# Early norms inside the pair units, earlier gates and routing, and band strips with the heads innermost

**Profile.** One profiled execution on the slowest core, in us unless ns is written; L12 is line 12 of the kernel. 1 busy time (PEld: TensorE's weight loads), 2 busy tenths in 40 slices (PEclk: granted clock), 3 DMA queues, 4 the chain that ended last, 5 costly groups with the idle time before them and its releaser, 6 DMA issues.

```text
span 1543.9 us, 23675 instructions
## 1 busy us (share of the span) xinstructions
PE 1078.8 (70%) x8994; PEld 538.0 (35%) x8995; DVE 1107.0 (72%) x1729; ACT 1080.5 (70%) x511; POOL 1058.8 (69%) x293
## 2 busy tenths in 40 slices
PE   5149943666768787877876886877787775168974
PEld 4126632111323323323322432332332344146653
DVE  7514457777897897987989789789798876325534
ACT  1014412999999989989999999998999961023431
POOL 0443312999899889979989989978998930612342
PEclk9999975999999889999999999989999996579987
DMA  9111151000353236037036134323604735941132
GB/s 317 36 46 51 50 204 57 1 0 0 108 75 93 73 67 136 1 110 140 26 110 110 56 110 74 92 72 68 136 1 116 159 116 172 140 98 32 42 96 87
DMA packets 131750, 134.24 MB, mean 87 GB/s; under 512 B 74553, under 2 KB 110786, under 8 KB 130370
## 3 DMA queue, kind: packets, MB, share of 16 engines
q1 hardware_dynamic: 126786, 122.83, 32.7%
q0 software_dynamic: 4864, 10.00, 2.2%
HBM read 76.36 MB, written 56.44 MB: 86 GB/s over the span
## 4 chain that ended last, share of the span: by engine, by line
POOL 42%; PE 19%; ACT 14%; issue 11%; DVE 10%; DMA 3%; SPq 1%; DVEq 0%; POOLq 0%; ACTq 0%
POOL A L539 39%; ACT A L601 6%; ACT A L607 6%; PE CT L1136 6%; PE ACC L1157 4%; POOL sorted_tokens L513 2%; PE ACC L1150 2%; DVE LT L745 1%; DMA band<-R 1%; DVE A L905 1%; DVE X L876 1%; PE ACC L1200 1%; DVE A L719 1%; PE MX L1251 1%; DVE RD L975 1%
## 5 line engine op out<-in xcount | busy, mean ns | idle before, releaser
L539 POOL TENSOR_TENSOR A<-DPAD 128x4092 f32<-128x4092 f32 (+5 forms) x96 | 691.9, 7228 | 71.1 <-PE ACC L1200 70.7
L1200 PE MATMUL ACC<-A,WSEL 128*32 128x512 f32 (+15 forms) x4032 | 505.2, 617 | 184.4 <-ACT A L601 154.8
L905 DVE SCALAR_TENSOR_TENSOR A<-SPAD,PCOL,CT 128x1022 f32<-128x1022 f32 (+15 forms) x504 | 596.9, 1246 | 47.6 <-PE ACC L1200 47.4
L601 ACT ACTIVATE A<-A,BDMG 128x3072 f32<-128x3072 f32 (+15 forms) x128 | 456.2, 3564 | 19.4 <-POOL A L539 18.8
L607 ACT ACTIVATE A<-A 128x3072 f32<-128x3072 f32 (+15 forms) x128 | 444.4, 3472 | 23.2 <-DVE A L905 23.2
L1200 PEld LDWEIGHTS ACC<-A,WSEL 128*32 128x32 f32 x4032 | 114.8, 112 | 461.4 <-issue 217.2
L539 POOL TENSOR_TENSOR A<-DPAD,DNOW 128x3072 f32<-128x3072 f32 (+3 forms) x32 | 218.4, 6825 | 58.9 <-DVE DPAD L889 50.2
L576 ACT ACTIVATE A<-A 128x512 f32<-128x512 f32 x88 | 55.4, 630 | 284.7 <-DVE A L862 284.7
L522 POOL DMA_INDIRECT expert_outputs<-A x88 | 85.3, 970 | 209.0 <-DVE A L869 203.3
L513 POOL DMA_INDIRECT sorted_tokens<-LT,A x64 | 62.3, 974 | 95.8 <-DVE A L828 76.9
L857 DVE TENSOR_SCALAR A<-ACC,COLS 128x128 f32<-128x128 f32 x48 | 16.8, 351 | 85.3 <-PE ACC L1143 80.7
(11 more groups left out here) (178 smaller groups left out, 1241.6 us busy)
## 6 DMA issues: line engine op xcount, KB each, us to landing
R<-band SPq DMA_DIRECT2D x32, 1024.0 KB, 7.7
exponentials<-LT SPq DMA_DIRECT2D x8, 2080.0 KB, 6.3
R<-exponentials SPq DMA_DIRECT2D x8, 2048.0 KB, 12.5
band<-R SPq DMA_DIRECT2D x128, 128.0 KB, 6.4
sorted_tokens<-R SPq DMA_DIRECT2D x2, 3096.0 KB, 13.4
A<-sorted_tokens SPq DMA_DIRECT2D x88, 64.5 KB, 1.9
YT<-in_L_ffn_b_dram SPq DMA_DIRECT2D x2, 2048.0 KB, 13.2
LT<-expert_outputs SPq DMA_DIRECT2D x8, 512.0 KB, 5.6
```

Of the source, the lines that this page charges most:

```text
L539: pool.tensor_tensor(DQ[m % 2][:, 0:n, lo:T], one, other, ALU.subtract).then_inc(diff_d, 1)
L601: act.activation(quad, quad, ACT.Gelu, bias=BDMG[:, :], scale=-1.0 if negated(m) else 1.0).then_inc(gelu_d, 1)
L905: last = dve.scalar_tensor_tensor(BQ[m % 2][:, i, lo:T], SPAD[:, PAD - back:PAD - back + T - lo], PCOL[:, HORIZON - 1 - j:HORIZON - j], SP ...
L1200: last = pe.matmul(sums[32 * q:32 * q + 32, cols], WSEL[:, kind, k, :], src, start=(k == 0), stop=(k == 3), tile_position=(0, 32 * q), ski ...
```

**Old kernel.**

- median of 3 runs: 1552.48 us (1552.39 to 1552.61)
- profiled execution: 1545.71 us, its span 1543.9 us
- busy PE, DVE, ACT, POOL: 70%, 72%, 70%, 69% of the span
- chain that ended last, by engine: POOL 42%, PE 19%, ACT 14%, issue 11%, DVE 10%, DMA 3%
- the same by line, the first three: POOL L539 39% (differences), ACT L601 and L607 6% each (GELUs)
- granted TensorE clock, 1220 to 1260 us: 1.00
- the same, 1260 to 1300, 1300 to 1340, 1340 to 1380 us: 0.70, 0.54, 0.60
- busy of the 16 DMA engines, 1260 to 1300 us: 0.78
- DMA packets of the span: 131750, of them 74553 under 512 B
- last long step of the chain before the first tile load of phase 1: a band write, 1348.31 to 1357.43 us

**Task.**

```python
x = x + 0.5 * ffn(layernorm(x))
x = x + attn(layernorm(x))
x = x + 0.5 * ffn(layernorm(x))

def attn(x):                      # 16 heads, 64 keys back, 16 dims of displacement a head
    strain = disp_win - disp[:, :, :, None, :]
    bond_logits = gelu(strain @ W_strain + rel_emb @ W_pos) @ W_bond
    damage = sigmoid(gelu(strain @ W_dmg + b_dmg) @ W_dmg_out + b_dmg_out)
    weights = softmax(where(cmask, bond_logits - 10 * damage, -inf))
    return einsum('bntd,bntde->bnte', weights, val_win) @ W_cproj

def ffn(x):                       # 8 experts, top 1
    xn = x * rsqrt(mean(x * x) + 1e-6) * rms_w
    scores = softmax(xn @ gate_w.T)
    e = argmax(scores)
    return (silu(xn @ W1[e] + b1[e]) @ W2[e] + b2[e]) * max(scores)
```

**Modification.** In three parts. The norms of the first three batches for phase 1 are computed by DVE in units 4, 5 and 7, and their steps use instructions with two tensor operands in place of tensor-scalar ones. The turning of the early tokens on PE starts within the last quad; gates and route follow the last unit's maxima at once, the denominators and reciprocals go behind the route, weights are loaded before the last skew, and the last unit's bands are issued by ACT's queue instead of SP's; the slots of the late work move to lower numbers. The strips and bands hold the heads innermost, so a band row is written as one run of 512 words and a numerator reads its head at a stride of 8 words. Buffers are moved for this (most of them by renaming, left out here).

```diff
-    NUMERATORS, CPROJ = (6, 10), (8, 12)
-    ADD_X, TURN, GATE, SHIFT, RANK, ROUTE = (9, 13), 16, 17, 18, 20, 21
-    SCATTER_LATE = 27
+    NUMERATORS, CPROJ = (2, 4), (4, 6)
+    ADD_X, TURN, GATE, SHIFT, RANK, ROUTE = (5, 7), 9, 10, 11, 13, 14
+    SCATTER_LATE = 17
     ADD_EARLY = 43
+
+
+    NORM_IN = {4: 0, 5: 1, 7: 2}
...
-            "p (h j) -> p h j", h=HH) for i in range(4)]
+            "p (j h) -> p j h", h=HH) for i in range(4)]
...
-        BW = [bw.rearrange("p i (h c) -> p i h c", h=HH) for bw in BWF]
+        BW = [bw.rearrange("p i (c h) -> p i h c", h=HH) for bw in BWF]
...
+        UID = [numbered_rows(LTF[0], 0, TILES), numbered_rows(YT, 0, EARLY), numbered_rows(LTF[1], EARLY * D, TB)]
...
+        def tokens_of(r, b, n):
+
+            if r < 2:
+                return UID[0][:, b * TB + n, 0:D]
+            return UID[1][:, b * TB + n, 0:D] if b < B - 1 else UID[2][:, n, 0:D]
...
+        def bands(queue, v):
+
+            for op in ("w0", "w1", "w2", "w3", "r0", "w4", "w5", "r1", "w6", "w7", "r2", "r3"):
+                n = int(op[1])
+                if op[0] == "w":
+                    queue.wait_ge(wt_ready, TB * v + n + 1)
+                    for z in range(P // KEYS):
+                        to = bass.AP(tensor=band_d.tensor, offset=(n * P + z * KEYS) * HH * BANDW,
+                                     ap=[[HH * BANDW + HH, KEYS], [1, HORIZON * HH]])
+                        queue.dma_start(to, WT[n % 4][z * KEYS:(z + 1) * KEYS, :, :].rearrange("p j h -> p (j h)")
+                                     ).then_inc(band_written[n % 4], 16)
+                else:
+                    for blk in (2 * n, 2 * n + 1):
+                        queue.wait_ge(band_written[blk % 4], 32 * (2 * v + blk // 4 + 1))
+                    if v == UNITS - 1 and n >= 2:
+
+                        queue.wait_ge(lts_turned, TB * UNITS)
+                    elif 4 * v + n - 1 > 0:
+                        queue.wait_ge(num_done, 4 * v + n - 1)
+                    if v == 0 and n == 0:
+
+                        queue.wait_ge(xs_cleared, 32)
+                    queue.dma_start(band_slot(v, n), band_d[2 * n:2 * n + 2].rearrange("i s c -> s i c")
+                                 ).then_inc(bw_loaded[n % 2], 16)
...
+                bands(sp, v)
+
+            sp.wait_ge(d_used, QUADS * UNITS - 1)
+            load_up(1)
             sp.wait_ge(d_used, QUADS * UNITS)
-            load_experts(1)
-            skew(UNITS - 1, 1)
-            sp.wait_ge(v_done, UNITS)
+            load_down(1)
+            sp.wait_ge(b_used, QUADS * UNITS - 1)
             sp.wait_ge(diff_d, QUADS * UNITS)
             load_biases(1)
-            bands(UNITS - 1)
+            skew(UNITS - 1, 1)
...
+            for b in range(1, B - 1):
+                evacuate(1, b)
             exponentials(UNITS - 1, 1)
-            for b in range(B - 1):
-                evacuate(1, b)
             gate_exponentials(1)
+            bands(act, UNITS - 1)
...
+            def norm_root(r, b, rms):
+
+                n = B * r + b + 1
+                def column(value):
+                    return value.broadcast_to([P, TB])
+
+                slope = 1.0 + RMS_EPS if rms else 1.0
+                dve.scalar_tensor_tensor(ARG, MOMENTS[:, :, 1], slope, column(EPS[rms]), ALU.mult, ALU.add
+                                         ).then_inc(norm_args, 1)
                 dve.wait_ge(norm_args, n)
                 bits = ROOT.bitcast(i32)
-                dve.tensor_scalar(bits, ARG.bitcast(i32), 1, None, ALU.logical_shift_right).then_inc(norm_roots, 1)
+                dve.tensor_tensor(bits, ARG.bitcast(i32), column(HALVING), ALU.logical_shift_right
+                                  ).then_inc(norm_roots, 1)
                 dve.wait_ge(norm_roots, 2 * n - 1)
-                dve.tensor_scalar(bits, bits, -1.0, float(0x5f3759df), ALU.mult, ALU.add).then_inc(norm_roots, 1)
+                dve.scalar_tensor_tensor(bits, bits, -1.0, column(MAGIC), ALU.mult, ALU.add).then_inc(norm_roots, 1)
...
+            def norm_apply(r, b):
+
                 for t in range(TB):
-                    last = dve.tensor_scalar(U[:, b * TB + t, :], X[:, b * TB + t, :], MOMENTS[:, t, 0:1],
-                                             ROOT[:, t:t + 1], ALU.subtract, ALU.mult)
+                    last = dve.scalar_tensor_tensor(tokens_of(r, b, t), X[:, b * TB + t, :], MOMENTS[:, t, 0:1],
+                                                    ROOT[:, t:t + 1].broadcast_to([P, D]), ALU.subtract, ALU.mult)
...
+                    if u in NORM_IN:
+                        early = NORM_IN[u]
+                        if m == 12:
+                            dve.wait_ge(x_added, 4 * early + 4)
+                            norm_moments_of(2, early)
+                        if m == 13:
+                            norm_root(2, early, True)
+                        if m == 15:
+                            norm_apply(2, early)
...
+            dve.wait_ge(u_transposed, 2 * B + 1)
+            dve.wait_ge(diff_d, QUADS * (UNITS - 1))
+            dve.tensor_copy(UT[1][0], LATE_TURNS[0][:, :]).then_inc(first_evacuated, 1)
             task(15, 1, UNITS - 2, B - 1)
             logits(UNITS - 1, 1, 3)
             for m in (0, 1):
                 task(m, 0, UNITS - 1, B - 1)
             dve.wait_ge(flat_written, 16 * (UNITS - 1))
-            for b in range(B - 1):
-                norm(2, b, True)
-                if b == 0:
-                    task(2, 0, UNITS - 1, B - 1)
-            route(1)
-            for m in range(3, 10):
+            route_shift(1)
+            route_pick(1)
+            task(2, 0, UNITS - 1, B - 1)
+            route_rest(1)
+            for m in (6, 7, 8, 9, 3, 4):
                 task(m, 0, UNITS - 1, B - 1)
...
+                    if u == UNITS - 1 and m == QUADS - 1:
+                        pe.wait_ge(diff_b, QUADS * UNITS)
+                        turn(2, 0)
...
-            for m in range(5):
-                piece(m, 0, UNITS - 1, B - 1)
+            pe.wait_ge(tanh_done, 4 * UNITS)
+            turn(2, 1)
+            piece(0, 0, UNITS - 1, B - 1)
+            pe.wait_ge(first_evacuated, 1)
+            turn(2, 2)
+            piece(1, 0, UNITS - 1, B - 1)
+            pe.wait_ge(u_evacuated, B + 1)
             for b in range(B - 1):
-                gate(1, b)
+                gate_matmuls(1, b, 1)
+            piece(2, 0, UNITS - 1, B - 1)
             ranks(1)
-            for m in range(5, 10):
+            pe.wait_ge(logits_ready, 4 * UNITS)
+            for m in (3, 4, 6, 7, 8, 9):
                 piece(m, 0, UNITS - 1, B - 1)
             pe.wait_ge(wt_ready, TB * UNITS)
+            pe.wait_ge(recip_done, 2 * UNITS)
```

More of the change, by code:

```diff
@@ L114, in prog @@
         B2S = [RD, DPAD[1]]
[L115 to L120, removed]
+        UT = [[AF[2][:, 0:T], AF[3][:, 0:T]] * 2,
+              [DPAD[0][:, 0:T], DNOW[0][:, 0:T], SPAD[:, 0:T], DPAD[0][:, 0:T]]]
+        GT = [[buffer[:, first + i * n * E:first + (i + 1) * n * E].rearrange("p (n e) -> p n e", e=E)
+               for i in range(8)] for buffer, first, n in ((AF[5], 0, TILES), (LTF[0], 1024, EARLY), (LTF[0], 2560, TB))]
+        XSF = [AF[4], AF[6]]
+        XS = [[xs[:, i * (D + 1):(i + 1) * (D + 1)] for i in range(UNROLL)] for xs in XSF]
+        XST = [[xst[:, i * P:(i + 1) * P] for i in range(2)] for xst in (AF[6], AF[6][:, 1032:1288])]
+        YB = [[AF[6][:, (2 + i) * D:(3 + i) * D] for i in range(4)],
+              [AF[6][:, 1288 + i * D:1288 + (i + 1) * D] for i in range(4)]]
         HB = [AF[7][:, i * FF:(i + 1) * FF] for i in range(2)]
@@ L125, in prog @@
                [SPAD[:, i * FF:(i + 1) * FF] for i in range(2)]]
[L126 to L142, removed]
+        TABLES = (AF[4][:, 1040:2048], LTF[0])
+        STAT = [t[:, 0:6 * TILES].rearrange("p (k n) -> p k n", k=6) for t in TABLES]
+        POS = [t[:, 192:224].bitcast(u32) for t in TABLES]
+        SCORE = [t[:, 224:256] for t in TABLES]
+        SMALL = [t[:, 256:304].rearrange("p (k e) -> p k e", k=6) for t in TABLES]
+        CNTI = [t[:, 304:312].bitcast(i32) for t in TABLES]
+        EIDF = [t[:, 312:360] for t in TABLES]
+        EID = [t[:, 360:408].bitcast(i32) for t in TABLES]
+        ONES = [t[:, 496:496 + P] for t in TABLES]
+        TRI = [t[:, 624:624 + P] for t in TABLES]
+        MARKS = [AF[2][:, 0:SORTED[0] * E], LTF[0][:, 3072:3072 + (EARLY + E) * E],
+                 LTF[0][:, 752:752 + (TB + E) * E]]
+        NORMS = sb("NORMS", [P, 92])
+        EPS = {True: NORMS[:, 88:89], False: NORMS[:, 89:90]}
+        HALVING = NORMS[:, 90:91].bitcast(i32)
+        MAGIC = NORMS[:, 91:92]
+        PARTS = NORMS[:, 0:48].rearrange("p (n k) -> p n k", k=6)
+        MOMENTS = NORMS[:, 48:64].rearrange("p (n k) -> p n k", k=2)
+        ARG, ROOT, STEP = (NORMS[:, 64 + 8 * k:72 + 8 * k] for k in range(3))
         COLS = sb("COLS", [P, E + 1])
@@ L213, in prog @@
         u_evacuated = sem("u_evacuated")
```

(102 more changed lines are left out.)

85 lines of the change are left out of this document (42 added, 43 removed).

**After the run.** The kernel now needs 2.2% more time.

| | before | after |
|---|---|---|
| median | 1552.43 us | 1585.97 us |
| ratio to before, 95% interval | | 1.022 (1.0201 to 1.024) |
| profiled execution, its span | 1545.71, 1543.9 us | 1584.53, 1582.7 us |
| POOL's last difference of the units ends | 1247.6 us | 1314.6 us |
| last logits added up (DVE) | 1257.3 us | 1334.3 us |

The kernel is slower by 2.2%. The end of the units lies 67.0 us later, and the stretch behind them is 28.2 us shorter (268.1 us instead of 296.3), which leaves 38.8 us of span. The page of the kernel after: DMA packets, the chain by engine, the costliest groups (busy, mean ns of one, idle before it and the releaser), and the band writes with KB each and us to landing.

What follows compares the result with a forecast made beforehand. It took one serial chain over PE, DVE and the SP queue, from the pair stage's last quad to the second FFN's first expert tile, as the bound. 37 + 10 - 6 = 41 us less gave 1511 us, range 1490 to 1532.

Steps and rivals of the forecast that it cites:

- The strips: Pair units: heads innermost make the band writes long runs, but numerators read with a stride of eight words; no us given.
- The norms: DVE in units 4, 5 and 7, where POOL leads: three norms add 20.5 us, about 6 us of them showing.
- The first expert tile 37 us sooner: Behind the last quad: tile turned at about 1325 instead of 1362.79, as norms leave the chain and bands the queue.
- The parts of the forecast for the positions: Behind the units: start about 1266, 9.1 us gate matmuls, 10.4 us route; positions at about 1287 instead of 1311.91.
- 10 us less of the late wait: Expert stage: of 13.3 us from first late scatter to next tile, 10 us go, late work moving up some ten tiles.
- The strongest way to a slower kernel: Stride doubles numerators (65.5 us, all exposed), norms' 20.5 us show fully, against 47 us won: about 1591 us; slower's chance 0.04.

**Why the prediction was wrong.**

The prediction was 1511 us, 41 us less; the kernel took 1585.97 us against 1552.43, 2.2% more. The change made the kernel slower for two causes of nearly the same size, both inside the pair units: the numerators' read of the bands at a step of 8 words, and the norms' small DVE instructions that wait out POOL's long ones. With neighbouring words read instead, the kernel after fell from a ratio to the kernel before of 1.022 to 1.0016 (2.0%; 34.9 us of its profiled span). Without the inverse roots of the three norms it fell to 1.0032 (1.9%; 39.7 us of its span). With the norms but without the step the units end 37.2 us later than before, with the step alone 39.9 us, and with both 67.0 us, so the two overlap by some 10 us and leave no rest for a third cause there. What the prediction counted on is there, but smaller than the two together.

- The strips: the prediction says that the numerators read them with a stride of eight words, but its sum had no term for this. This is the first step that failed. The read doubled the numerators (262 to 388 ns a matmul, busy 65.5 to 125.8 us, for they overlap), 7.5 us a unit. PE is busy 70% of the span, but the numerators stand in its order ahead of the reductions that POOL and DVE wait for, and so 3.5 to 7.1 us were lost in each of units 1 to 4 and 7. The strips alone in the kernel before made it 36.5 us slower, after getting back 11 us before the first tile with the shorter band writes.
- The norms: of the 20.5 us that go into DVE's work of units 4, 5 and 7, the prediction let 6 us show, with no row for the 6. This is the second step that failed. Three instructions on 8 columns, 0.17 us each elsewhere, lasted 14.3, 14.3 and 8.9 us in the three units, because they waited for POOL instructions to end; the rest of the norms' work hardly showed. Behind the first norm DVE's differences came 16 us later, then ACT's GELUs, PE's reductions and POOL, and through that the two units behind a norm grew by 14 and 17 us (143.2 and 146.6 us, without the roots 129.6 and 129.7), and the last logits came 8.5 us later behind POOL's end. The term was taken from durations of a stretch where POOL was idle. With the norm's instructions written with scalars again the kernel was no faster (ratio 1.0271), so the two-tensor form did not take the wait away, nor did it cause it.
- The first expert tile 37 us sooner: this held in the main. From the end of the units to the first tile the kernel after took 84.6 us instead of 115.2, and without the roots 74.4 us. (The parts of the forecast for the positions add up to 1285.5 us and not to 1287, which decides nothing.)
- 10 us less of the late wait: nearly twice what came. The 13.3 us that it was taken from run from the first late scatter to the next tile, but PE computed through 3.6 us of them; its idle time before that tile fell from 9.64 to 3.96 us, so 5.7 us of the 10 came. The expert stage still took 183.5 us instead of 181.1, because the last unit's numerators stand in it and took 7.6 us more; with numerators that read neighbouring words it was 176.2.
- The strongest way to a slower kernel named both causes, a doubled numerator and exposed norms, with 1591 us; it was given 0.04. The doubling came nearly as priced (60.3 us more busy time instead of 65.5), but not all of it was exposed, and it was held unlikely without a row that spoke against it. For the norms the rival took 20.5 us of work as the cost, where it was 37.5 us in nine small instructions, nearly all of it waiting. That 1591 lies close to the measured time is in part luck: one cost was too high and the other too low.

With strips as before and the norms in one piece behind the units, the rest of the change made the kernel 0.8% faster than before (0.9917, interval 0.9894 to 0.9939). Not tried: norms inside the units in a form that does not wait, together with strips as before.

**What to carry to other kernels.**

Work that moves into a stage must be priced with what runs beside it there: a DVE instruction with 8 columns cost 7.0 us beside POOL and 0.17 us without, so look at the other engine's instruction length before counting the work moved. A layout that makes a transfer longer in its runs moves the step to whoever reads next; price that read, on an engine that looks idle too, if it stands in order ahead of what the bounding engine waits for. For a moving operand of fp32, a step of 2 words was nearly free here (8.92 against 8.56 us) and a step of 4 cost as much as one of 8.

**What the runs showed of the hardware.**

- A matmul's moving operand in fp32 with its words 1, 2, 3, 4, 5, 6 and 8 apart: 8.56, 8.92, 12.46, 15.86, 16.18, 16.04 and 16.12 us for the same 272 matmuls, at a granted clock of 1.00. The Trainium skill, page "SBUF — State Buffer", section "Door 1: The DMA port swizzle", says that SBUF is read in lines of 16 bytes, that at least two hits a line are needed for full rate, and that fp32 can be stepped by 4 for free. The trace agrees with the two hits (step 2, with two words in a line, costs 4% more) and contradicts the free step of 4 (85% more); the measurement decides.
- DVE instructions of both forms, with two operands in SBUF and with one and scalars, lasted up to the end of the POOL instruction in flight (7.02 and 7.00 us for 128x8), while DVE's differences with one operand in SBUF and one in PSUM ran at 1.2 us beside the same POOL instructions. The Trainium skill, the same page, section "Who interferes with whom", says that a DVE instruction with two SBUF inputs contends with a POOL instruction that reads SBUF, for ports that it calls an exclusive lock, and that tensor_scalar can contend too in its two-port modes. The trace agrees with the first, and with the second as far as the wait goes; the mode itself shows in no row here.
- Band writes of the same bytes in runs of 512 words instead of 64 landed in 2.4 us instead of 6.4.
